# ScalarE makes GpSimd's copy of x2 behind x1 of the next part

### What is the reference?

```python
e = jnp.stack([tbl_0[ids[:, 0]], ..., tbl_31[ids[:, 31]]], axis=1)      # 512 x 32 x 16
x0 = e; xk = x0; outs = []
for W in (W0, W1, W2):                                                  # 32 x hk_1 x 64
    xk = jax.nn.relu(jnp.einsum('bmd,bhd,mhk->bkd', x0, xk, W))
    outs.append(jnp.sum(xk, axis=2))
h = jnp.concatenate([jnp.concatenate(outs, axis=1), dense_ctx], axis=1) # 512 x 208
h = jnp.maximum(h @ W_top1 + b_top1, 0.0)
h = jnp.maximum(h @ W_top2 + b_top2, 0.0)
y = h @ W_top3
```

### What does the change do?

In layer 1 of part n, ScalarE no longer fills the copy of x2 between x2 and `both`. It fills it at the end of layer 0 of part n+1, after x1, x1's copy and `both` of that part; for the last part it is still made in its own layer 1, now behind `both`. Since the copy reads the bank of ps_y later than `both`, TensorE also waits for the copy before it writes that bank again.

```diff
+            def copy_x2(part):
+
+                bank, half = STAGES.index((1, part)) % Y_BANKS, width(part) // 2
+                if pool_done(2, part - 2) > 0:
+                    act.wait_ge(z_pool, pool_done(2, part - 2))
+                relu(x2_copy[part % 2], low, bank, half, x2_copied)
+                relu(x2_copy[part % 2], high, bank, half, x2_copied)
+
             copy_spread(0)
             square_spread(0)
             for n, (layer, part) in enumerate(STAGES):
...
                     relu(ps_x2[:, part % 2], low, bank, half, x2_ready)
                     relu(ps_x2[:, part % 2], high, bank, half, x2_ready)
-                    if part > 1 and pool_done(2, part - 2) > 0:
-                        act.wait_ge(z_pool, pool_done(2, part - 2))
-                    if POOL2[part] > 0:
-                        relu(x2_copy[part % 2], low, bank, half, x2_copied)
-                        relu(x2_copy[part % 2], high, bank, half, x2_copied)
                     relu(both[part % 2], high, bank, half, both_ready)
...
                     relu(x3, low if part == SUMS3[j][0] else high, bank, half, x3_ready)
+
+                if layer == 0 and part > 2 and POOL2[part - 1] > 0 and (layer, part) not in INSIDE:
+                    copy_x2(part - 1)
+                if layer == 1 and part == LAST and POOL2[part] > 0:
+                    copy_x2(part)
...
                         pe.wait_ge(both_ready, both_count(was, its))
+                    if was == 1 and POOL2[its] > 0:
+                        pe.wait_ge(x2_copied, 4 * copies(POOL2, its))
```

### What did one profiled run look like?

One profiled execution on the slowest core, in us unless ns is written; L12 is line 12 of the kernel. 1 busy time (PEld: TensorE's weight loads), 2 busy tenths in 40 slices (PEclk: granted clock), 3 DMA queues, 4 the chain that ended last, 5 costly groups with the idle time before them and its releaser, 6 DMA issues.

```text
span 323.0 us, 6668 instructions
## 1 busy us (share of the span) xinstructions
PE 301.6 (93%) x2756; PEld 200.4 (62%) x2756; DVE 281.1 (87%) x160; ACT 154.2 (48%) x411; POOL 236.5 (73%) x159
## 2 busy tenths in 40 slices
PE   4998597689899999899999999999999999999997
PEld 2686474455565666466666666666666666666665
DVE  0279798799999989999999999999999998999631
ACT  1145231837182728345463539273655738271513
POOL 4777775476888997999758885899789864638640
PEclk9999989999999999999999999999999999999999
DMA  6375969976849696969459684959294957700000
GB/s 198 80 232 173 377 216 406 371 311 226 350 139 396 185 355 226 353 237 371 186 200 378 208 360 146 402 204 397 51 391 169 323 235 265 306 2 0 2 0 0
DMA packets 22367, 76.14 MB, mean 236 GB/s; under 512 B 4705, under 2 KB 11617, under 8 KB 14530
## 3 DMA queue, kind: packets, MB, share of 16 engines
q1 hardware_dynamic: 12354, 70.20, 55.9%
q10 hardware_dynamic: 5888, 4.47, 4.6%
q0 software_dynamic: 4096, 1.06, 3.3%
HBM read 73.61 MB, written 2.10 MB: 234 GB/s over the span
## 4 chain that ended last, share of the span: by engine, by line
PE 51%; DVE 25%; POOL 7%; DMA 6%; issue 6%; ACT 3%; SPq 0%; DVEq 0%; ACTq 0%
PE ps_y L672 45%; DVE z L435 24%; POOL x L337 7%; DMA x_rows<-x 2%; DMA wide<-x_rows 2%; PE ps_mlp L601 2%; DMA x<-in_tables_dram,idx 2%; DVE pooled L381 1%; ACT ps_x L490 1%; PE ps_mlp L594 1%; DMA ids<-in_ids_dram 1%; PE ps_mlp L596 1%; ACT x_copy L490 1%; PE ps_y L699 1%; PE ps_mlp L605 0%
## 5 line engine op out<-in xcount | busy, mean ns | idle before, releaser
L435 DVE TENSOR_TENSOR z<-ps_x,wide 128x2048 f32<-128x2048 f32 (+1 forms) x121 | 254.6, 2161 | 15.1 <-ACT wide L469 4.5
L672 PE MATMUL ps_y<-z,w 128*64 128x256 f32 (+1 forms) x2048 | 222.0, 368 | 14.8 <-DVE z L435 14.1
L672 PEld LDWEIGHTS ps_y<-z,w 128*64 128x64 f32 x2048 | 140.5, 137 | 87.7 <-DVE z L435 16.4
L337 POOL DMA_INDIRECT x<-in_tables_dram,idx x128 | 121.6, 950 | 36.4 <-issue 35.1
L353 POOL TENSOR_TENSOR z_own<-x_copy,wide 128x2048 f32<-128x2048 f32 x25 | 114.1, 4569 | 34.2 <-ACT x_copy L490 23.5
L490 ACT ACTIVATE ps_x<-ps_y 64x256 f32<-64x256 f32 (+1 forms) x128 | 44.4, 347 | 90.3 <-PE ps_y L672 87.6
L672 PE MATMUL ps_y<-z_own,w 128*64 128x256 f32 x400 | 47.3, 379 | 0.0
L672 PEld LDWEIGHTS ps_y<-z_own,w 128*64 128x64 f32 x400 | 28.6, 137 | 14.5 <-POOL z_own L353 0.2
L490 ACT ACTIVATE x_copy<-ps_y 64x256 f32<-64x256 f32 x96 | 36.3, 378 | 2.4
L490 ACT ACTIVATE both<-ps_y 64x256 f32<-64x256 f32 (+1 forms) x68 | 24.9, 366 | 1.7
L490 ACT ACTIVATE x<-ps_y 64x256 f32<-64x256 f32 (+1 forms) x34 | 12.4, 366 | 26.5 <-PE ps_y L672 26.0
(11 more groups left out here) (42 smaller groups left out, 66.3 us busy)
## 6 DMA issues: line engine op xcount, KB each, us to landing
wide<-x_rows SPq DMA_DIRECT2D x60, 1024.0 KB, 9.4
base<-x_rows SPq DMA_DIRECT2D x15, 256.0 KB
wide<-x_rows SPq DMA_DIRECT2D x6, 512.0 KB, 5.2
x<-in_tables_dram,idx POOLq DMA_INDIRECT x128, 4.2
x_rows<-x ACTq DMA_DIRECT2D x15, 128.0 KB, 2.0
w<-in_w_dram ACTq DMA_DIRECT2D x1, 1024.0 KB, 6.1
top<-in_W_top_dram ACTq DMA_DIRECT2D x1, 512.0 KB
top1a<-in_W_top_dram ACTq DMA_DIRECT2D x1, 256.0 KB
```

What stands on the lines that cost most here:

```text
L337: nc.gpsimd.indirect_dma_start(x0[:, n * D:(n + 1) * D], None, ins["tables"], bass.IndirectOffsetOnAxis(ap=idx[:, n:n + 1], axis=0)).then_ ...
L435: nc.vector.tensor_tensor(z[:, n % ZSLOTS, :, 0:pw], one.unsqueeze(1).broadcast_to([P, 4, pw]), by_tile(tiles(part, a, b), part), ALU.mult ...
L672: mm = nc.tensor.matmul(ps_y[K * c:K * c + K, bank, 0:half], weights, moving[:, c * half:(c + 1) * half], start=t == 0, stop=t == total - 1)
```

### How fast was the old version?

| | |
|---|---|
| median of 3 runs | 326.41 us (325.14 to 327.16) |
| the profiled execution | 325.06 us, span 323.0 us, granted clock 0.995 of full speed |
| TensorE (PE) busy | 301.6 us, 93% |
| VectorE (DVE) busy | 281.1 us, 87% |
| GpSimd (POOL) busy | 236.5 us, 73% |
| ScalarE (ACT) busy | 154.2 us, 48% |
| chain that ended last, by engine | PE 51%, DVE 25%, POOL 7%, DMA 6%, issue 6%, ACT 3% |
| VectorE's z (line 435) | 121 instructions, 2161 ns each, 15.1 us idle before them |
| GpSimd's z (line 353) | 25 instructions, 4569 ns each, 34.2 us idle before them, 23.5 of it put down to ScalarE's copies |

### What happened to the run time?

The kernel now needs 0.5% less time.

| | before | after |
|---|---|---|
| median of 20 runs | 326.54 us (324.98 to 330.15) | 324.83 us (323.12 to 327.76) |
| ratio | | 0.995, 95% interval 0.9928 to 0.9972 |
| span of the profiled execution | 323.0 us | 322.9 us |
| GpSimd's idle time before its products (line 353) | 34.2 us | 33.8 us |
| of it put down to ScalarE's copies | 23.5 us | 13.5 us |

What follows compares the result with a forecast made beforehand. VectorE and TensorE were nearly full (87% and 93%), so a late x1 costs only where VectorE lacks other products. Gains of 0.7 and 0.5 us, 1.2 in all, off 326.41 gave 325.2 us, range 323.8 to 326.8.

Steps and rivals of the forecast that it cites:

- x1 would start 1.6 us earlier: ScalarE, layer 0 of the next part: with the 1.58 us of x2 copy pieces gone from in front, x1 starts near 266.0.
- two waits of VectorE for x1: VectorE's waits of 0.84 us and 0.51 us (at 94.09) for x1, counted as gains of 0.7 and 0.5 us.
- in the middle of the span VectorE hardly waits: VectorE, mid-span: hardly any wait for x1 there, so no gain was counted beyond the 0.84 and 0.51 us waits.
- Two more waits for x1: VectorE at 251.71 and 286.49: waits of 0.31 and 0.63 us, not counted because the chain there runs on TensorE alone.
- the 1.35 us that the prediction held to be the most that could be won: Upper limit of the gain: VectorE's two counted waits for x1, 0.84 + 0.51 us.
- The feared new wait of TensorE for the x2 copy: TensorE before reusing the bank: it now waits for the x2 copy, with about 0.8 us spare.
- The strongest way to a slower end: If ScalarE starts some 1 us later, TensorE stalls about 0.2 us in some ten parts: 328.5 us; over 1% slower, chance 0.04.
- 0.8 us to spare: ScalarE's sequence of pieces ends at 271.54 and TensorE's next stage starts at 272.31, leaving about 0.8 us.
- GpSimd was not held up: GpSimd needs the x2 copy only behind its own layer 1 product of 4.57 us, so the copy is not late.
- ring of engines: Around the change: TensorE finishes layer 0, ScalarE makes x1, VectorE multiplies it into z, TensorE takes z.

### Why was the prediction right, and where it missed?

The forecast was 325.2 us, a gain of 1.2 us out of 326.41, within 1%; measured were 324.83 us against 326.54, a ratio of 0.995 (0.9928 to 0.9972).

**Main cause: x1 of the next part reaches VectorE earlier in parts where VectorE had run out of other products.** VectorE waited for x1 in parts 5, 11, 14, 15 and 16. With only the four x2 copies ahead of the first four of these x1 moved, the kernel took 324.07 us against 326.84 before on the same chip, a ratio of 0.9902 (0.985 to 0.9955). With only the six other copies moved it took 326.67, which cannot be told from before. With x1 early and GpSimd's copy as late as before it took 324.05 us, with GpSimd's copy early and x1 late 327.28, and no run of the first was as slow as the fastest of the second. The traces give the sharper answer. Stretches of TensorE's work are measured there between the starts of its square product of layer 0, which comes once in every part. In every kernel in which the x1 concerned came early, the stretch from part 4 to part 6 fell by 0.61 or 0.62 us (x1 of part 5) and the one from part 8 to part 16 by 0.86 or 0.87 (x1 of parts 11, 14 and 15). Where these x1 stayed late, neither was shorter by more than 0.02. So neither the total of moved work nor GpSimd's earlier start makes these 1.48 us.

**That x1 would start 1.6 us earlier was right.** ScalarE empties TensorE's bank in pieces, one relu each; from x2's first piece to x1's first piece it took 3.94 us before (267.61 - 263.67, part 15) and 2.33 us after. TensorE's bank for x1 had been ready since 265.78, and x1's pieces stood behind those of the copy and of `both`. The Trainium skill's page "PSUM — Partial Sum Buffer", section "Engine vs sequencer instructions", says that ScalarE's queue is strictly first in, first out; the trace agrees, with those 1.83 us between the ready bank and x1.

**The size of the gain through x1 was close, its terms were not all the right ones.** The prediction counted two waits of VectorE for x1: 0.5 us at part 5 (of 0.51) and 0.7 at part 15 (of 0.84). TensorE's stretch from part 4 to part 6 became 0.61 us shorter, and the one from part 15 to part 16 0.62 (18.03 to 17.41), so the two were off by about 0.1 us each, in opposite directions. At part 5 the whole wait counted, and more: in an unbroken row VectorE's products start 2.20 us apart, although one takes 2.29 (seven take 15.47 us), so a wait costs some 0.09 us beyond the idle time that its row shows, 0.60 for 0.51.

**The step that failed is "in the middle of the span VectorE hardly waits".** There was a wait of 0.15 us for x1 of part 11, and it was left out. First VectorE before, then after the change:

```profile
184.35 15.48 DVE L435 TENSOR_TENSOR z<-ps_x,wide 128x2048 f32<-128x2048 f32 x7
199.99 2.29 DVE L435 TENSOR_TENSOR z<-ps_x,wide 128x2048 f32<-128x2048 f32 x1 [0.15 <-issue]
```

```profile
185.15 17.66 DVE L435 TENSOR_TENSOR z<-ps_x,wide 128x2048 f32<-128x2048 f32 x8
```

The eight products took 17.93 us before (184.35 to 202.28) and 17.66 after, so the wait cost VectorE 0.27 us. VectorE then runs without a gap until 251 us, so the delay stays with it and meets TensorE at 242 us, where its weight loads sat idle for 0.56 us before and 0.34 after:

```profile
242.06 1.49 PEld L672 LDWEIGHTS ps_y<-z,w 128*64 128x64 f32 x16 [0.56 <-DVE z L435]
```

```profile
242.59 1.49 PEld L683 LDWEIGHTS ps_y<-z,w 128*64 128x64 f32 x16 [0.34 <-DVE z L435]
```

The stretch from part 13 to part 14 fell from 17.53 to 17.32 us, and that 0.21 us is the third term. It also fell with only the copies of parts 10, 13 and 14 moved (17.31 us), and not with only those of 3, 6, 8, 12, 15 and 16 (17.53). Two more waits for x1, 0.31 us at part 14 and 0.63 at part 16, were rightly left out: the stretch from part 14 to 15 stayed at 16.65 us, and from part 16 to the end both kernels take 39.8 us. The terms through x1 are thus 0.61 + 0.21 + 0.62 = 1.44 us; the stretches give 1.48 (0.61 from part 4 to 6, 0.87 from part 8 to 16). Both are more than the 1.35 us that the prediction held to be the most that could be won.

**A possible second gain was not seen.** VectorE waited for a load of part 7's rows into `wide`, the other input of its products, for 1.31 us before and 0.16 after, and the stretch from part 6 to part 8 was shorter by the same 1.15 us. With only the copies of parts 10, 13 and 14 moved, so with nothing moved ahead of that wait, it was 0.64 us; with only GpSimd's copy early it was gone, and the time of that kernel could not be told from before (0.9924 to 1.0038). How much of it belongs to the change stays open. The measured 1.7 us needs about 0.2 beyond the 1.48, and its interval (0.9 to 2.4 us) needs none; the interval of the kernel with x1 early and its copy late (2.0 to 5.4 us) does lie above 1.48, which suggests that something beside these x1 counted there; its wait for the load was 0.26 us, but that this made the difference is not shown.

**The feared new wait of TensorE for the x2 copy did not come.** The strongest way to a slower end was that TensorE, which now waits for the x2 copy before it writes the bank again, would stall. The last piece of the copy ended at 272.07 us (270.48 + 1.59, part 14's copy), and the first weight load of the stage that writes that bank again began at 272.84: 0.8 us to spare, as was read. No wait of TensorE for the copy is listed in the whole trace. GpSimd was not held up either, nor did it gain: its idle time before its products is 34.2 us before and 33.8 after. The part put down to ScalarE's copies fell from 23.5 to 13.5 us, and that put down to TensorE's work rose from 4.0 to 11.1.

**TensorE's busy share does not show any of this.** Its matmuls have one gap of 0.25 us between parts 15 and 16 before the change, yet the stretch had 0.62 us to give. The Trainium skill's "Perfetto Trace Analysis", section "Identifying the Most-Contended Engine", says that matmul busy time is not a good measure of how near TensorE is to its limit and names the busy share of the weight loads as one to use instead. The trace agrees on the first: matmul busy time is 301.6 us in both profiles. The weight loads' share is 62% in both too; what showed the loss were idle times ahead of single loads, 0.37 and 0.70 us behind part 15's late x1.

### What carries over to other kernels?

In a ring of engines, order the pieces of the least busy engine by who is waiting: the copy that its reader needs last goes last. Count a wait not only where the chain of waits passes at that moment: a delay on an engine that then runs without a gap reappears at the next place where its reader catches up, here 42 us later. To measure an effect of 0.5%, compare the time between two milestones in the traces (starts of the same instruction in two parts), not the spans, and look for a wait in between that changes by itself, as the one for a load did here.

### What was not expected?

Layer 0 of part 4, up to which all these kernels do the same work in the same order, was reached anywhere from 71.57 to 74.30 us in seven of the eight traces (76.44 in the other), a spread larger than the gain. Behind it the work repeats almost exactly, but for the wait for the wide load: from part 8 to part 16 the four kernels with the copies of parts 10, 13 and 14 moved and x1 early took 138.32 or 138.33 us, and the three with those copies in their old place took 139.17 to 139.19. The last, with GpSimd's copy ahead of x1, took 139.79.
